# Second attention of a transformer block: four heads walk all query tiles of a batch, queries and keys are stored in 1 KB pieces, the output is projected once per batch

### What does this kernel compute?

```python
x = x + attn_b(layernorm(x))
def attn_b(query):                       # 16 heads of 8, WINDOW = 128
    q, k, v = (query @ W.T for W in (Wq, Wk, Wv))
    q, k = apply_rotary(q), apply_rotary(k)
    scores = einsum('bhqd,bhkd->bhqk', q, k) * 8 ** -0.5
    i, j = arange(T)[:, None], arange(T)[None, :]
    scores = where((j > i) | (j < i - 127), -inf, scores)
    out = einsum('bhqk,bhkd->bhqd', softmax(scores), v)
    return out.reshape(B, T, D) @ Wo.T + bo
```

### What was edited?

A step is now four heads (q) of one tile (j) with q outside: four heads walk all four tiles of a batch before the next four heads come. The buffer in DRAM is laid out by group, so that a group is stored at once, in pieces of 512 columns (1 KB). Loads are per four heads: one of queries, and nine of keys (three parts, each to three places of 8 rows) in place of three. Values and their differences are prepared per four heads. The output is collected for the batch; then four tiles are turned, copied, projected and added together.

```diff
@@ -237,19 +237,19 @@
         part = [quarter[k].bitcast(BF16)[:, 0:2 * PARTS * N].rearrange("p (m c n) -> p m c n", m=2, c=PARTS)
                 for k in (0, 2)]
         vE = sb("vE", [P, TILES + 1, HB * VW])
-        qb = h[:].rearrange("p t d -> p (t d)").bitcast(BF16).rearrange("p (j c) -> p j c", j=GT)
-        kb = sb("kb", [P, GT + 1, HB * P], BF16)
+        qb = h[:].rearrange("p t d -> p (t d)").bitcast(BF16).rearrange("p (q k n) -> p q k n", q=NQUAD, k=QUAD)
+        kb = sb("kb", [P, NQUAD, QUAD, P + N], BF16)
         nm = sb("nm", [P, 2, QUAD])
         pb = quarter[1].rearrange("p (b k j) -> p b k j", b=LANES, j=P)
         pT = quarter[3].rearrange("p (b c) -> p b c", b=LANES)
         pTc = quarter[0].rearrange("p (b c) -> p b c", b=LANES)
-        vp = sb("vp", [P, 2, HB, VC])
-        vd = sb("vd", [P, 2, HB, VC])
+        vp = sb("vp", [P, 2, GT, QUAD, VC])
+        vd = sb("vd", [P, 2, GT, QUAD, VC])
         oS = sb("oS", [P, 2, NQUAD * P])
         rden = sb("rden", [P, 2, HB])
-        ob = sb("ob", [P, 2, D])
-        oT = sb("oT", [P, 2, P])
+        ob = sb("ob", [P, GT, D])
+        oT = sb("oT", [P, N])
         mark = sb("mark", [P, P], BF16)
 
...
@@ -259,7 +259,7 @@
         xn_dram = [dram(f"xn_dram{r}", (B * N, D)) for r in range(2)]
         y_dram = [dram(f"y_dram{r}", (SLOTS, D)) for r in range(2)]
-        qk_dram = dram("qk_dram", (TILES, 2, PARTS, HDB, HB, P), BF16)
+        qk_dram = dram("qk_dram", (GROUPS, 2, PARTS, HDB, HB, N), BF16)
         const_in = sem("const_in")
...
@@ -380,7 +380,10 @@
 
         TURN_LAG, WEIGH_LAG = 2, 5
-        TAKE_LAG, TURN_RES_LAG, NORM_LAG, TURN_OUT_LAG, OT_LAG, PROJ_LAG, ADD_LAG, STATS_LAG = 9, 9, 11, 11, 12, 12, 13, 14
+        QK_LANDED = 16 * (PARTS * PARTS + 1)
+        TAKE_LAG, TURN_RES_LAG, NORM_LAG = 9, 9, 11
+        LAST = STEPS - GT
+        TURN_OUT_LAG, OT_LAG, PROJ_LAG, ADD_LAG, STATS_LAG = LAST + 11, LAST + 12, LAST + 12, LAST + 13, LAST + 14
         def slots(eng, slot):
 
...
@@ -461,30 +464,29 @@
             def store_parts(i, u):
                 sp.wait_ge(part3, i * 4 + (2 * u + 6))
-                for j in range(GT):
-                    dst = qk_dram[tile((i * 2 + u) * GT + j)].rearrange("t m c d h n -> (d h) (t m c) n")
-                    sp.dma_start(dst, part[u][:, :, :, j * P:(j + 1) * P].rearrange("p m c n -> p (m c) n"))\
-                        .then_inc(parts_out[u], 16)
-
-            def load_qk(g, j):
-
-                t = g * GT + j
-                qsrc = qk_dram[tile(t), 0].rearrange("t a d h n -> t (a d) (h n)")
-                sp.dma_start(qb[0:KROWS, j], qsrc.broadcast_to([PARTS, PARTS * HDB, HB * P])).then_inc(qk_in[j], 16)
+                dst = qk_dram[tile(i * 2 + u)].rearrange("t m c d h n -> (d h) (t m c) n")
+                sp.dma_start(dst, part[u].rearrange("p m c n -> p (m c) n")).then_inc(parts_out[u], 16)
+
+            def load_qk(g, q):
+
+                hs = slice(q * QUAD, (q + 1) * QUAD)
+                qsrc = qk_dram[tile(g), 0, :, :, hs].rearrange("t a d h n -> t (a d) (h n)")
+                sp.dma_start(qb[0:KROWS, q].rearrange("r k n -> r (k n)"),
+                             qsrc.broadcast_to([PARTS, PARTS * HDB, QUAD * N])).then_inc(qk_in[q], 16)
                 for c in range(PARTS):
-                    ksrc = qk_dram[tile(t), 1, c].rearrange("t d h n -> t d (h n)")
-                    sp.dma_start(kb[c * PARTS * HDB:(c + 1) * PARTS * HDB, j + 1],
-                                 ksrc.broadcast_to([PARTS, HDB, HB * P])).then_inc(qk_in[j], 16)
+                    ksrc = qk_dram[tile(g), 1, c, :, hs].rearrange("t d h n -> (t d) h n")
+                    for r in range(c * PARTS, (c + 1) * PARTS):
+                        sp.dma_start(kb[r * HDB:(r + 1) * HDB, q, :, P:], ksrc).then_inc(qk_in[q], 16)
             sp.wait_ge(fills, 5)
-            sp.dma_start(kb[KROWS:KR1, 0, :].rearrange("r (h p) -> r h p", p=P),
+            sp.dma_start(kb[KROWS:KR1, :, :, 0:P].rearrange("r q k p -> r (q k) p"),
                          mark[0:1, :].unsqueeze(1).broadcast_to([1, HB, P])).then_inc(mark_in, 16)
             sp.wait_ge(fills, 6)
             sp.wait_ge(mark_in, 16)
             store_parts(0, 0)
             store_parts(0, 1)
-            sp.wait_ge(parts_out[0], 16 * GT)
+            sp.wait_ge(parts_out[0], 16)
             for i in range(1, GROUPS // 2):
                 for u in range(2):
                     if i > 1:
...
@@ -492,12 +494,12 @@
                         load_qk(0, (i - 2) * 2 + u)
                     store_parts(i, u)
             for u in range(2):
-                sp.wait_ge(parts_out[u], 16 * GT * (GROUPS // 2))
+                sp.wait_ge(parts_out[u], 16 * (GROUPS // 2))
             with sp.Fori(1, GROUPS) as g:
-                for j in range(GT):
-
-                    sp.wait_ge(s_ready, (g - 1) * (2 * STEPS) + 2 * min(j + 2, GT) * NQUAD)
-                    load_qk(g, j)
+                for q in range(NQUAD):
+
+                    sp.wait_ge(s_ready, (g - 1) * (2 * STEPS) + 2 * (q + 1) * GT)
+                    load_qk(g, q)
             ffn(3)
             ot = out.rearrange("(t p) d -> p t d", p=P)
...
@@ -625,24 +627,23 @@
 
             by_group(pool, rests, 1)
             pool.wait_ge(v_copied, GROUPS + 2)
-            def heads(v):
-                return v.rearrange("p t (h c) -> p (t h) c", c=VW)
-
-            def values(g, j):
-
-
-                t = g * GT + j
-                hold(pv_done, (t + 1) * NQUAD)
-                pool.tensor_copy(vp[:, j % 2, :, 0:VW], heads(vE[:, tile(t), :])).then_inc(vt_ready, 1)
-                pool.tensor_tensor(vd[:, j % 2, :, 0:VW], heads(vE[:, tile(t + 1), :]), heads(vE[:, tile(t), :]),
-                                   ALU.subtract).then_inc(vt_ready, 1)
-
-
-            pool.wait_ge(parts_out[0], 16 * GT * (GROUPS // 2))
+            def values(g, q):
+
+
+                def heads(t):
+                    return vE[:, bass.ds(t, GT), q * QUAD * VW:(q + 1) * QUAD * VW].rearrange("p t (h c) -> p t h c", c=VW)
+
+                hold(pv_done, (g * NQUAD + q + 1) * GT)
+                pool.tensor_copy(vp[:, q % 2, :, :, 0:VW], heads(g * GT)).then_inc(vt_ready, 1)
+                pool.tensor_tensor(vd[:, q % 2, :, :, 0:VW], heads(g * GT + 1), heads(g * GT), ALU.subtract)\
+                    .then_inc(vt_ready, 1)
+
+
+            pool.wait_ge(parts_out[0], 16 * (GROUPS // 2))
             with pool.Fori(0, GROUPS) as g:
                 for s in range(STEPS):
-                    if s % NQUAD == 0:
-                        values(g, s // NQUAD)
+                    if s % GT == 0:
+                        values(g, s // GT)
                     pool.wait_ge(pT_copied, g * STEPS + s + 1)
                     pool.tensor_tensor(pTc[:, s % LANES].rearrange("p (k q) -> p k q", q=P),
...
@@ -782,10 +783,9 @@
 
             def slot(g, s):
                 g0, s0, there = step_at(g, s, OT_LAG)
-                if there and s0 % NQUAD == 0:
-                    j = s0 // NQUAD
-                    act.wait_ge(oT_ready, g0 * GT + j + 1)
-                    act.activation(oT[:, j % 2], bank[6 + j % 2][:, 0:P], ACT.Copy).then_inc(oT_copied, 1)
+                if there and s0 == 0:
+                    act.wait_ge(oT_ready, g0 + 1)
+                    act.activation(oT[:], bank[7], ACT.Copy).then_inc(oT_copied, 1)
                 g0, s0, there = step_at(g, s, TURN_LAG)
                 if there:
                     if isinstance(g, int) and (g, s) == (0, TURN_LAG):
...
@@ -1128,47 +1128,51 @@
                     dve.tensor_reduce(nm[:, par, 2 * half:2 * half + 2], sc[:, 2 * half:2 * half + 2, 0, :], AX_X, ALU.max,
                                       negate=True).then_inc(nm_ready, 1)
-            def take_out(g, j):
-
-                dve.wait_ge(pv_done, (g * GT + j + 3) * NQUAD)
-                dve.tensor_copy(oS[:, j % 2], bank[6 + j % 2]).then_inc(oS_ready, 1)
-
-            def normalise(g, j):
-
-                o = bank[6 + j % 2].rearrange("p (h c) -> p h c", c=VC)
-                dve.wait_ge(oq_ready, g * GT + j + 1)
-                dve.reciprocal(rden[:, j % 2].unsqueeze(2), o[:, :, HDB:VW]).then_inc(rden_ready, 1)
-                dve.wait_ge(rden_ready, g * GT + j + 1)
-                dve.tensor_tensor(ob[:, j % 2].rearrange("p (h c) -> p h c", c=HDB), o[:, :, 0:HDB],
-                                  rden[:, j % 2].unsqueeze(2).broadcast_to([P, HB, HDB]), ALU.mult).then_inc(o_ready, 1)
-
-            def add_out(g, j):
-                t = g * GT + j
-                dve.wait_ge(wo_done, t + 1)
-                dve.tensor_tensor(flat(x[:, tile(t), :]), flat(x[:, tile(t), :]), bank[6 + j % 2][:, P:2 * P], ALU.add)\
-                    .then_inc(x_added, 1)
+            def take_out(g, q):
+
+                dve.wait_ge(pv_done, (g * NQUAD + q + 3) * GT)
+                dve.tensor_copy(oS[:, q % 2], bank[6 + q % 2]).then_inc(oS_ready, 1)
+
```

(117 more changed lines are left out.)

### Where does the old version spend its time?

How to read it: one execution, slowest core, us unless ns; L and a number is a source line. 1 busy time by engine, 2 the same in 40 slices (tenths; PEclk the granted TensorE clock), 3 DMA queues, 4 the chain that set the end, 5 groups by cost and what they waited for, 6 DMA issues and landing times.

```text
span 927.9 us, 18611 instructions
## 1 busy us (share of the span) xinstructions
PE 635.0 (68%) x5346; PEld 447.8 (48%) x5346; DVE 484.9 (52%) x1379; ACT 459.2 (49%) x1091; POOL 551.9 (59%) x547
## 2 busy tenths in 40 slices
PE   0940445988777504963999999999965697677750
PEld 0330433665555402532776777777753365455430
DVE  5537773111111066883888999999967311111106
ACT  0514322433333243755988999999932243433314
POOL 6066103677777561774877777777710367777754
PEclk9975665999999855985999999999976599999985
DMA  5000120122222250444221111111111012222217
GB/s 183 0 1 0 57 79 24 46 81 89 74 74 76 64 200 1 101 121 125 78 80 77 78 78 78 78 78 78 42 53 38 23 44 80 92 74 74 75 44 267
DMA packets 61856, 69.67 MB, mean 75 GB/s; under 512 B 31872, under 2 KB 46208, under 8 KB 61056
## 3 DMA queue, kind: packets, MB, share of 16 engines
q1 hardware_dynamic: 53632, 52.49, 16.9%
q0 software_dynamic: 8192, 16.79, 5.7%
HBM read 48.28 MB, written 20.97 MB: 75 GB/s over the span
## 4 chain that ended last, share of the span: by engine, by line
PE 34%; DMA 23%; POOL 11%; issue 10%; DVE 9%; SPq 8%; ACT 2%; DVEq 1%; POOLq 0%; ACTq 0%
DMA sb_kb<-qk_dram 14%; PE bank L1304 10%; DMA sb_results<-xn_dram,sb_tcol 6%; POOL sb_results L568 6%; PE bank L1274 3%; POOL y_dram L574 3%; SPq L476 3%; PE bank L1370 2%; PE ps_s L1347 2%; SPq L466 2%; PE ps_s L1283 2%; PE ps_s L1296 2%; PE ps_s L1187 2%; DVE sb_results L1053 2%; PE bank L1357 2%
## 5 line engine op out<-in xcount | busy, mean ns | idle before, releaser
L568 POOL DMA_INDIRECT sb_results<-xn_dram,sb_tcol x128 | 122.8, 959 | 147.2 <-DVE sb_ecol L1032 109.7
L648 POOL TENSOR_TENSOR sb_results<-sb_results,sb_c_causal_t 128x512 f32<-128x512 f32 x128 | 163.1, 1276 | 54.0 <-ACT sb_results L795 52.2
L725 ACT ACTIVATE sb_results<-ps_s 128x512 f32<-128x512 f32 x96 | 57.3, 597 | 205.6 <-PE ps_s L1296 205.6
L574 POOL DMA_INDIRECT y_dram<-sb_results,sb_ecol x128 | 125.2, 978 | 56.0 <-issue 37.2
L801 ACT ACTIVATE sb_results<-ps_s,sb_nm 128x128 f32<-128x128 f32 x512 | 146.3, 370 | 12.8 <-DVE sb_nm L1128 12.8
L1304 PE MATMUL bank<-sb_w2b,sb_results 128*128 128x128 f32 x1024 | 126.5, 284 | 0.0
L1304 PEld LDWEIGHTS bank<-sb_w2b,sb_results 128*128 128x128 f32 x1024 | 123.7, 201 | 1.4 <-issue 1.0
L1124 DVE COPY_PREDICATED ps_s<-sb_causal,ps_s 128x256 f32<-128x256 int32 x256 | 97.6, 425 | 38.0 <-PE ps_s L1347 37.7
L1048 DVE COPY sb_xs<-ps_s 128x512 f32<-128x512 f32 x32 | 22.1, 692 | 167.3 <-PE ps_s L1283 167.3
L1347 PE MATMUL ps_s<-sb_kb,sb_h 73*128 73x256 bf16 x512 | 80.4, 281 | 28.0 <-ACT sb_results L801 14.4
L1128 DVE TENSOR_REDUCE sb_nm<-ps_s 128x2 f32<-128x256 f32 x256 | 95.9, 417 | 0.0
(11 more groups left out here) (165 smaller groups left out, 1090.0 us busy)
## 6 DMA issues: line engine op xcount, KB each, us to landing
sb_h<-qk_dram SPq DMA_DIRECT2D x32, 288.0 KB
sb_kb<-qk_dram SPq DMA_DIRECT2D x96, 96.0 KB
sb_results<-y_dram SPq DMA_DIRECT2D x6, 1024.0 KB, 9.2
qk_dram<-sb_results SPq DMA_DIRECT2D x32, 192.0 KB, 3.4
xn_dram<-sb_h SPq DMA_DIRECT2D x16, 256.0 KB, 2.0
sb_w1b<-in_w SPq DMA_DIRECT2D x16, 256.0 KB, 2.8
sb_w2b<-in_w SPq DMA_DIRECT2D x16, 256.0 KB, 3.4
sb_results<-xn_dram,sb_tcol POOLq DMA_INDIRECT x128, 2.5
```

The source lines that it names most:

```text
L568: pool.indirect_dma_start(xg[:, k, j, :], None, xn_dram[n], bass.IndirectOffsetOnAxis(ap=tcol[:, k, j:j + 1], axis=0))\
L574: pool.indirect_dma_start(y_dram[n], bass.IndirectOffsetOnAxis(ap=ecol[:, k, j:j + 1], axis=0), ys[:, k, j, :], None).then_inc(y_out[r][k] ...
L648: pool.tensor_tensor(pTc[:, s % LANES].rearrange("p (k q) -> p k q", q=P), pT[:, s % LANES].rearrange("p (k q) -> p k q", q=P), C["causal_ ...
```

### How long did it take before?

| | |
|---|---|
| median of 3 runs | 930.18 us (927.29 to 931.5) |
| the profiled execution: its own time, its span | 929.66 us, 927.9 us |
| busy: TensorE, VectorE, ScalarE, GpSimd | 635.0 (68%), 484.9 (52%), 459.2 (49%), 551.9 (59%) us |
| loads of keys in the chain of waits | 14% of the span |
| projections of the second attention | from about 358 to 429 us |
| its steps | from about 415 to 675 us; its last output is added at 679.9 us |
| pieces moved by DMA under 512 B | 31,872 of 61,856 |

### What did the forecast say?

SyncE was taken to bound the batch loop: 28 loads of 9.1 us from 433 put the stage's end near 712 instead of 680.6, 31 us more, taken as 25. Predicted 955 us, range 914 to 968.

### Did it help?

New time over old: 0.9738, so faster.

The change makes the kernel faster: 907.36 us in the median (904.23 to 908.05) against 930.84 us before; the ratio is 0.9738, 95% interval 0.9687 to 0.9788. The profiled execution took 906.87 us with a span of 905.0 us, 22.9 us less than before. 955 us had been forecast.

A forecast was written before the change was run, and what follows sets the result against it.

The forecast's parts named there:

- SyncE becomes the bound: Batch loop of the second attention: ten issues make a load 9.1 us against 7.56 for four steps; 28 loads take 255 us.
- the fixed price of an issue: SyncE's loads: an issue costs a nearly fixed 0.718 us in the median, whatever its size; a query issue takes 0.77.
- the strongest way to the other side: SyncE in the batch loop: a 32 KB issue costs under 0.5 us and the queue keeps up, about 915 us; faster 0.21.
- all engines are nearly level: Second attention: four steps take 7.56 us, and TensorE, VectorE and ScalarE each need most of that.
- the favourable case, 915 us: Second attention: issues under 0.5 us, SyncE's queue keeping up, an earlier start and lighter VectorE give about 915 us; faster 0.21.
- the loop's loads start about 14 us earlier: Start of the batch loop: its first load goes out near 433 instead of 447.21, through quicker stores of the last groups.
- save SyncE up to 6 us a group: SyncE's queue before the batch loop: one store replaces four that keep it about 7.5 us, each last group some 6 us quicker.
- cost 4 us more each: First batch's loads, before the loop: some 4 us longer, from 6 more issues of 0.72 us.
- About 3 us in all on VectorE: Output of each batch: four additions of 0.28 us become one of about 0.69, about 3 us in all.

### Why was the prediction wrong?

I forecast a slower kernel, 955 us; it became faster, 907.36 us against 930.84.

**The main cause of the outcome.** Most of the gain is in the key loads. Their source was repeated three times by its outermost dimension; the change writes them as plain loads of 8 rows. With only that edit made to the kernel before, it took 910.74 us, against 931.84 us without it on the same chip. With three loads of the same size kept, only without the repeat in the source, it took 910.29 against 931.78. (This last kernel leaves out that each part of the keys stands three times, so its scores are others.) So about 20 of the 23 us (by the ratios 18 and 21) come from a side of the change that its title doesn't name: the repeat is gone from the key loads.

Before, these loads and those of the queries, which have the same repeat, kept about three of the 16 DMA engines busy (share 0.19 in every stretch from 500 to 590 us, at 78 GB/s) and paced the steps: 237.5 us from GpSimd's first to its last masked copy of a step. From 500 to 590 us there was no moment with fewer than three packets in flight. With the repeat gone from the key loads the steps take 222.5 to 224.6 us in each kernel, at a share of 0.26 to 0.32. The Trainium skill, page "DMA: Bandwidth & Descriptors", section "Rules for kernel authors", says that an outermost dimension smaller than 16, such as a leading broadcast of c copies, confines a whole DMA to at most c engines. The trace agrees: three copies, and 0.19 x 16 = 3.0 engines.

The repeat also made an issue longer, but SyncE did not pace the steps before: with the repeat in place it waited 78.2 of the 210 us from 430 to 640 us for TensorE to release buffers.

**The step that SyncE becomes the bound: a load is ten issues, 9.1 us where the steps want 7.56.** This step failed, and it set the sign. I took 0.718 us as the fixed price of an issue, since a query issue with three times the bytes cost 0.77. But both have the repeated source. A plain issue took 0.278 us (8 rows) and 0.314 us (24 rows). A load of ten issues took 4.5 us, and SyncE still waited 48.4 of 210 us for released buffers. The kernel before already held plain issues for comparison: constants at 0.43 us, stores from 0.372 us. I noted cheap issues, under 0.5 us, only as the strongest way to the other side, with 0.21 for a faster kernel.

**The step that all engines are nearly level and four steps take 7.56 us.** The starting point was wrong too. The engines were busy, but the chain of waits named key loads for 71.8% of the stretch from 500 to 580 us, and the DMA share stood at 0.19. The working leaves out both. This is why even the favourable case, 915 us, was too slow: beyond the lighter output addition it held no gain of pace, and the pace gave 13.5 us. That the kernel became faster, as this case said, came mostly by a way that it doesn't name.

**The step that the loop's loads start about 14 us earlier.** The direction was right; they started 19.0 us earlier (447.21 to 428.24), 2.0 of it from stages ahead. One store in place of four was expected to save SyncE up to 6 us a group; the four had taken 7.5 to 8.6 us, and one took 0.41. But part of that was the repeat in the key loads ahead of them: with nine plain key loads alone the four stores took 4.4 to 5.2 us, and the loop's loads started at 438.38, so about half of the earlier start is the key loads'. Putting four stores back into the kernel after made it some 4 us slower. The key loads between the stores were expected to cost 4 us more each; they cost 2 to 4 us more.

**"About 3 us in all on VectorE" from the output per batch.** No gain is seen. The kernel before with nine key loads (910.74 us) and the kernel after with four stores (911.14 us) differ by the order of the steps and the output per batch, and by what goes with them (values, loads and release per four heads), and are equal within their spread. One addition of 0.686 us in place of four of 0.28 does lighten VectorE, but the steps take 224.1 us with nine key loads alone and 224.0 in the kernel after, so it bought no pace. The end of the stage became longer: 9.4 us behind the last masked copy instead of 6.5. I didn't test how these divide.

**The sum, as measured.** Key loads about -20 us, order and output about 0, one store about -4 us; together roughly the 23 us found. Cut to the stage alone, from the layer's normalisation to the next layer's statistics, the profiles give much the same: 323.2 us before, 303.3 with nine plain key loads, 305.4 with four stores in the kernel after, 299.5 after; so -20, +2 and -6.

### What carries over to other kernels?

A DMA share that stays flat at a small fraction while the chain of waits names loads is a sign of a few full engines, not of idle DMA: multiply it by 16 and compare with the outermost dimension of the loads. Here it was worth writing a source repeated by its outermost dimension as several plain loads, even though they are more issues. Price an issue from one of the same shape, not from the nearest one in the loop.

### What did the runs show of the hardware that I had not expected?

- The repeat also made the issue itself long: 0.718 us for 24 rows of 4 KB from 8 rows repeated three times, 0.314 us for the same 24 rows of 4 KB from 24 rows, 0.278 us for 8 rows.
- From 500 to 590 us of the kernel before, three busy engines moved 78 GB/s, by estimate 26 GB/s each (78 / 3). In the kernel before, a packet of 4 KB took 159 ns in the median of that stretch, which is 26 GB/s too.
- From 500 to 590 us the packets in flight gather at three, and, with plain key loads, at a second number: at eight with loads of 8 rows (13.9 of the 90 us), at twelve with loads of 24 rows (9.5 us).
